# Where the relus of four rounds stand in two engines' queues: behind a round's first parts, or two rounds ahead behind its last ones

**Profile.** The page is one execution under the profiler, slowest core; times in us unless marked ns, Lnnn a source line. Parts: engine busy times, 40 slices in busy tenths (PEclk is TensorE's granted clock), DMA queues, the critical chain, the costliest instruction groups (busy, mean ns, idle before and its releaser), DMA issues.

```text
span 833.4 us, 61037 instructions
## 1 busy us (share of the span) xinstructions
PE 728.8 (87%) x27570; PEld 591.5 (71%) x27570; DVE 611.9 (73%) x1126; ACT 492.3 (59%) x1008; POOL 254.2 (31%) x272
## 2 busy tenths in 40 slices
PE   0799999989599999587779999999999999999980
PEld 0455555556268999433569999999989999999970
DVE  5466666665803322578769999999999999999985
ACT  0444444442423332366658878888778788888864
POOL 2122222220000000000235454444465665656631
PEclk9999999999889999789999999999999999999995
DMA  6200000000000000000000000000000000000005
GB/s 241 91 3 1 0 0 0 0 2 1 4 4 4 4 4 4 4 1 1 3 4 0 0 0 0 0 0 0 0 0 0 0 0 0 0 0 0 0 2 201
DMA packets 4062, 12.03 MB, mean 14 GB/s; under 512 B 879, under 2 KB 1275, under 8 KB 3972
## 3 DMA queue, kind: packets, MB, share of 16 engines
q1 hardware_dynamic: 1716, 4.88, 1.6%
q10 hardware_dynamic: 1714, 4.20, 1.4%
q0 software_dynamic: 576, 2.10, 0.6%
HBM read 6.99 MB, written 4.19 MB: 13 GB/s over the span
## 4 chain that ended last, share of the span: by engine, by line
PE 67%; DVE 18%; ACT 8%; issue 4%; DMA 1%; POOL 1%; DVEq 0%; ACTq 0%; POOLq 0%
PE psum L1024 17%; PE psum L953 17%; PE psum L900 13%; PE psum L979 8%; PE psum L971 5%; DVE wide L610 5%; DVE wide L613 4%; ACT wide L425 4%; ACT wide L421 3%; PE psum L923 2%; DVE offs L698 2%; DMA xs<-in_x_dram 1%; DVE stats L645 1%; DVE wide L777 1%; DVE xs L654 1%
## 5 line engine op out<-in xcount | busy, mean ns | idle before, releaser
L511 ACT ACTIVATE wide<-psum 128x512 f32<-128x512 f32 x576 | 301.3, 600 | 13.1 <-PE psum L953 6.2
L953 PE MATMUL psum<-wide,sels 125*32 125x256 bf16 x4608 | 231.1, 274 | 2.6 <-issue 2.0
L1024 PE MATMUL psum<-wide 128*32 128x64 f32 x8192 | 193.8, 219 | 3.1 <-issue 3.1
L722 DVE TENSOR_SCALAR wide<-wide 128x1024 f32<-128x1024 f32 x256 | 180.3, 725 | 1.2 <-ACT wide L511 1.1
L1024 PEld LDWEIGHTS psum<-wide 128*32 128x32 f32 x8192 | 168.4, 109 | 4.7 <-issue 3.6
L729 DVE COPY wide<-psum 128x1024 f32<-128x1024 f32 x128 | 156.0, 1219 | 2.0
L361 POOL COPY wide<-offs 125x256 bf16 (+1 forms) x64 | 28.9, 451 | 386.8 <-DVE offs L698 212.9
L353 POOL TENSOR_SCALAR wide<-wide 128x512 f32<-128x512 f32 x64 | 136.5, 2133 | 7.2 <-ACT wide L511 7.2
L900 PE MATMUL psum<-img,offs 32*32 32x512 f32 x3456 | 112.4, 610 | 5.8 <-ACT img L453 5.8
L979 PE MATMUL psum<-wc,wide 32*64 32x128 f32 x4096 | 112.7, 283 | 1.3 <-issue 1.3
L818 PEld LDWEIGHTS psum<-wide 128*64 128x64 f32 x2048 | 70.3, 137 | 61.0 <-DVE wide L621 60.0
(11 more groups left out here) (101 smaller groups left out, 772.1 us busy)
## 6 DMA issues: line engine op xcount, KB each, us to landing
xs<-in_x_dram ACTq DMA_DIRECT2D x4, 512.0 KB, 8.5
xs<-in_x_dram SPq DMA_DIRECT2D x4, 512.0 KB, 8.0
out_dram<-wide SPq DMA_DIRECT2D x4, 512.0 KB, 4.0
out_dram<-wide POOLq DMA_DIRECT2D x4, 512.0 KB, 4.8
offs<-in_cw_dram ACTq DMA_DIRECT2D x1, 576.0 KB
sels<-in_sel_dram ACTq DMA_DIRECT2D x1, 562.5 KB
wide<-in_dsc_dram ACTq DMA_DIRECT2D x1, 288.0 KB
offs<-in_dwd_dram ACTq DMA_DIRECT2D x1, 288.0 KB
```

The costliest lines, as they stand in the source:

```text
L511: nc.scalar.activation(hat_tile(par, i), use_bank(par, hat_use(i)).rearrange("p (q n) -> p q n", q=2), ACT.Abs).then_inc(d_read, 1)
L722: nc.vector.tensor_scalar(v, v, 1.0, 1.0, ALU.min, ALU.subtract).then_inc(v_ready, 1)
L953: last = mm(bank[c, e * SL:(e + 1) * SL], sels[:, k, c], oc[0:NROW, par, :], start=(e == 0), stop=(e == 1))
L1024: last = mm(ps[O_BANK][C * q:C * q + C, cols], w, v, start=(group == 0), stop=(group == GROUPS - 1))
```

**Starting point.**

- median of three runs: 836.1 us (835.29 to 838.27)
- the profiled execution, its own time: 835.34 us
- its span in the trace: 833.4 us
- granted TensorE clock, mean: 0.965
- busy share of the span: PE 87%, DVE 73%, ACT 59%, POOL 31%
- offsets' stage, from the norm's end to the last third part: 350.7 to 401.2 us
- loop of the deformable branches: from about 402 us to 795 us

**Task.**

```
def offset_branch(x, dw_w, dw_b, bn_g, bn_b, pw_w, pw_b):
    h = conv2d(x, dw_w, dw_b, padding=1, groups=x.shape[1])
    h = jax.nn.relu(batchnorm(h, bn_g, bn_b))
    return conv2d(h, pw_w, pw_b, padding=0)
...
offset_x = offset_branch(x, offx_dw_w, offx_dw_b, offx_bn_g, offx_bn_b, offx_pw_w, offx_pw_b)
offset_y = offset_branch(x, offy_dw_w, offy_dw_b, offy_bn_g, offy_bn_b, offy_pw_w, offy_pw_b)
out_x = dsc_axis(x, offset_x, dscx_w, 'x')
out_y = dsc_axis(x, offset_y, dscy_w, 'y')
```

**Modification.** The relu of round rd + 1, which stood between the first and the second part of round rd, is taken out there. Behind the third part of round rd now stands the relu of round rd + 2, and the relus of rounds 0 and 1 are both made before the first round. The same is done on ACT and on DVE. No instruction is added or taken away, no buffer and no semaphore changes, and PE's program is untouched.

```diff
@@ parts_x (ACT) @@
                                              psum[0:ONE_ROW + 1, 2 * n * CH:(2 * n + 2) * CH], ACT.Identity,
                                              bias=vecs[0:ONE_ROW + 1, V_PWB:V_PWB + 1]).then_inc(done, 1)
-                    if done is part1[0] and rd + 1 < ROUNDS:
-                        relu_y_round(rd + 1)
+
+                if rd + 2 < ROUNDS:
+                    relu_y_round(rd + 2)
 
             act.wait_ge(norm_done, BN + 1)
             relu_y_round(0)
+            relu_y_round(1)
             for rd in range(ROUNDS):
                 parts_x(rd)
@@ parts_y (DVE) @@
                                                 vecs[0:ONE_ROW + 1, V_PWB + 1:V_PWB + 2], None, ALU.add).then_inc(done, 1)
-                    if done is part1[1] and rd + 1 < ROUNDS:
-                        relu_round(rd + 1)
+                if rd + 2 < ROUNDS:
+                    relu_round(rd + 2)
 
             relu_round(0)
+            relu_round(1)
             for rd in range(ROUNDS):
                 parts_y(rd)
```

**Effect.** Faster: a run takes 0.89% less time than it did.

The changed kernel took 829.45 us (median of four runs, 828.09 to 830.22), the kernel before 836.67 beside it (835.29 to 838.27): a ratio of 0.9911, 95% interval 0.9887 to 0.9935. The forecast was 828.5 in a range of 826.4 to 832.0, faster with a chance of 0.86. It was made against the 836.1 of the first three runs of the kernel before; beside that of the same group of runs the gain is 7.2 us, where the sum was 7.6.

A forecast was written before the change was run, and what follows sets the result against it. The stage was taken as bound by hand-overs between DVE and PE, prolonged by mid-round relus. Ending it at 393.6 instead of 401.2 saves 7.6 us: 835.34 to 827.7, or 828.5 against 836.1; range 826.4 to 832.0.

The forecast's parts named there:

- the sum: Stage of the four rounds: its end moves from 401.2 to 393.6, a gain of 7.6 us, at the full clock.
- the four places named: DVE idle time left: 1.5 us before the first p1a, 0.9 in round 0, 0.9 and 0.4 in round 3.
- the hole: PE's wait behind the mid-round relu in rounds 0, 1 and 2: 2.5 us each, lengthening the round in full.
- not free: Relus of rounds 2 and 3 behind p3b precede the next p1a in DVE's queue; each takes DVE 2.51 us.
- The first two rivals: Low clock in rounds 1 and 2, gain 4, time 832 (0.11); or from round 1 to the end, 843 (0.03).
- the new pause: PE, finished with L923, waits about 1.2 us for p1a behind the relu, once per new round.
- the 1.3 allowed for the loop's start: Start of the loop behind the stage: its time can move by 1.3 us either way.
- the third rival: The loop takes the stage's gain back, or L923 waits for the moved relu (gain 3.5); no or little gain, 0.06.
- ACT does the same: Round 0 on ACT: its relu also delays p2a, with relu at 359.83 and p2a at 361.81.

The follow-up runs named there:

- e9: The changed kernel again, nothing altered, measured on the same chip beside two other runs: 827.65 us, ratio 0.990 to the kernel before.
- e7: Against the changed kernel, POOL makes DVE's relus of rounds 2 and 3, starting after DVE's relus of rounds 0 and 1: 826.33 us, ratio 0.988.
- e4: Against the changed kernel, the relus behind the last parts are the next round's, with only round 0's made ahead of all: 841.23 us, ratio 1.007.
- e3: Against the changed kernel, only ACT's relus are moved; DVE's stay between first and second parts as in the kernel before: 835.35 us, ratio 1.000.
- e1: The changed kernel again, nothing altered, for a second trace: 829.11 us, ratio 0.991 to the kernel before.
- e2: Against the changed kernel, only DVE's relus are moved; ACT's stay between first and second parts as in the kernel before: 829.52 us, ratio 0.993.
- e8: Against the changed kernel, ACT is freed in round 0 only; its relus of rounds 2 and 3 stand mid-round in rounds 1 and 2: 829.31 us, ratio 0.992.
- e6: Against the changed kernel, POOL makes DVE's relu of round 2, in two instructions right behind the norm: 832.42 us, ratio 0.995.

**Why the prediction was right.**

**The sum.** 7.6 us were forecast for the stage, with round 0's L923 as it was. The stage fell by 8.15, of which 0.65 is that L923 (5.26 in place of 5.91; e9, the same kernel, has 5.91): 7.50 remain. The steps fit singly. From p1b of round 0 to p1a of round 1 DVE was to need 5 x 1.19 + 2.51 = 8.46, and needed 367.15 - 358.67 = 8.48. From there to the next p1a 9.65, and it was 9.67. The idle time that was to remain, 3.7 us in the four places named, was 3.2; the difference is round 0's, 0.37 in place of 0.9, where L923 was the shorter one. That the hole went into the round's length in full is seen in e7: from p1a to p1a its rounds 1 and 2, with no relu on DVE, take 8.74 and 8.74 us, and round 1 before, at a clock of 1.00, took 11.23, 2.49 more. The relus that now run beside L923 cost nothing extra, as was assumed: DVE's first instruction took 1.34 or 1.35 each time, L923 behind them 3.67.

That the time, too, came near the sum is partly luck. In the traced execution round 0's L923 gave 0.65 and the stages ahead 0.25, and the loop took 1.9 back; none of the three is in the sum. The three groups of runs of the changed kernel gained 7.2, 6.9 and 9.0 us at the median.

**What covers the moved relus.** L923 covers the relu of round 1, as forecast. e4 shows the price without cover, 4 us of waiting in front of each L923. For the relus behind p3, "not free" was right too: e7 takes them off DVE and gains 1.9 us for the two.

**The clock.** No low clock in rounds 1 to 3: 1.00 from 363.6 to 392.8, with L923 at 3.67 each time. Before, its three later rows were 4.11, 3.67 and 4.48 (2.85 of it the first half), so at least 1.25 of the 7.50 us are clock that the holes had cost. The subtractions ran slower as well, at 0.57 in round 0 and 0.69 in round 2; what that cost the stage is not counted here. The first two rivals therefore fall; the new pause was 0.78 us, not 1.2. What the page "TensorE: Matmul & The Clock Gate" of the Trainium skill says (Part 1, "A second HAM failure mode": short idle times between groups of matmuls can make the clock swing) did not come about with this pause. Longer holes were followed by a lower clock in most cases, not in all: behind PE's waits of 2.46 and 2.63 us in rounds 1 and 2 of e3, and of 4.04 in e4, L923 took 4.79 to 5.10 us. Behind the same hole in round 0 of e3 L923 took 3.66, but there the seven matmuls ahead of it had run at 0.51, 3.24 us in place of 2.05; and in round 1 of the kernel before, where the holes were as long as in rounds 0 and 2, the clock stayed at 1.00.

**The loop.** It moved as a whole but for one pass. That pass lost 2.0 us in the profiled run, more than the 1.3 allowed for the loop's start, through a longer pause of PE (2.05 us in place of 1.50) and the clock behind it. e1 and e9 show that the changed kernel can run without it, and with it 6.5 us of the gain are left, so the third rival falls as well.

**What was off.** The prediction gave both engines the same part ("ACT does the same"). In the kernel before, DVE's relu alone makes the hole (e3). ACT's alone, with DVE's gone, costs 1 us in round 0 and not a hole per round (e2, e8). The sum did not rest on it, because it followed DVE. And POOL, which the prediction named only as one that waits, could do part of the work.

**To carry to other kernels.**

A step that is needed a round later belongs where its engine waits anyway, and the deadline counts as much as the place: behind the last parts the relu of the next round made the kernel 0.7% slower, and that of the round after it 0.9% faster. Follow the engine that has the most work from hand-over to hand-over; moving the same step on the other engine was worth 1 of 8 us. Short holes in PE's work cost their own length and can cost part of it again, where the clock falls behind them as it did before in rounds 0 and 2 and not in round 1; a forecast that took L923 at the full clock in the kernel before would have been 1.25 us short.

**What the runs showed that was not expected.**

- POOL's two instructions of a relu over 128x2048 f32 differ: multiply and add took 2.05 us, the maximum with one scalar operand 5.37 (e7, nothing of DVE's going from SBUF to SBUF beside them). The estimate for e6 was 8.5 for either, four times a 128x512 instruction of the loop, whose mean is 2.13 us.
- In the first passes of the loop PE stands still five times for 1.07 to 2.05 us, and waits for nothing that the profile shows; DMA packets of the instruction queue run in the same stretch. It is so in the kernel before too (1.07 to 1.58), and what it is stays open.
- The stages ahead of this one ended between 349.77 and 353.23 us in eleven traces, in kernels that are the same up to there. A change of 2 us is seen in the trace of its stage, and hardly in the time.
